# A blocked recurrent scan: reads, base rows, outputs and near products spread over steps 0 to 2, edge rows in six passes

## The diff under test

Step 0 of a block keeps behind its sum of squares only the two near products, which stood at the end of the block before (for block 6 they still stand there). The base rows of the next block and the reads of the second half come behind step 1, the near outputs and the outputs of the last block behind step 2. The cross products of the next block are spread over steps 1 to 6 instead of 0 to 6 (block 6 keeps its steps), with the pair of the second last block at the end. The edge rows of the second half are made and copied in step 2 instead of 1, and take six passes of TensorE instead of eight: one matmul takes both kinds for the first state. VectorE stores the near coefficients in step 1 (of block 6 in step 0).

```diff
-        SPAN = BLK - 1
+        SPAN = BLK - 2
+        EARLY_NEAR = (NB - 2,)
 
         def items(n):
...
             steps = [[] for _ in range(BLK)]
             if n == NB:
                 return steps
-            cross = [(k, x) for k in reversed(range(n)) for x in range(2)]
+            cross = [(k, x) for k in [n - 1, *reversed(range(n - 2)), *range(max(n - 2, 0), n - 1)] for x in range(2)]
             for i, (k, x) in enumerate(cross):
-                steps[i * SPAN // len(cross)].append(("cross", k, x))
-            for i, (k, x) in enumerate(cross):
+                at = BLK - 1 - SPAN + i * SPAN // len(cross) if n < NB - 1 else i * (SPAN + 1) // len(cross)
+                steps[at].append(("cross", k, x))
                 if k < n - 1:
-                    steps[min(i * SPAN // len(cross) + 1, BLK - 1)].append(("read", k, x))
-            steps[-1] += [("near", n, x) for x in range(2)]
+                    steps[at + 1].append(("read", k, x))
             return steps
...
                 for x in range(2):
                     read_rows(n, n - 1, x, SECOND)
+
+            def read_rest_out(n):
                 read_near_out(n - 1)
...
                 for x in range(2):
-                    for kind in range(2):
-                        i = kind if x == 0 else 1 - kind
-                        if h:
-                            pe.wait_ge(x_out, stored[n, "near", n, x])
-                            src = s.near[:, n % 2, x, i, :, :]
-                        else:
-                            pe.wait_ge(x_out, stored[n, "cross", n - 1, x])
-                            src = s.cross[:, n - 1, x, i, FIRST, :]
-                        at = 2 * P + (2 * x + kind) * HALF * BATCH
-                        ins = pe.matmul(wtb[:, at:at + HALF * BATCH].rearrange("p (t b) -> p t b", b=BATCH), pick[:, h, :], src,
-                                        start=True, stop=True, skip_group_check=True)
+                    if h:
+                        pe.wait_ge(x_out, stored[n, "near", n, x])
+                        src = s.near[:, n % 2, x, 0:2, :, :]
+                    else:
+                        pe.wait_ge(x_out, stored[n, "cross", n - 1, x])
+                        src = s.cross[:, n - 1, x, 0:2, FIRST, :]
+                    own = wtb[:, 2 * P + x * P:3 * P + x * P].rearrange("p (i t b) -> p i t b", i=2, b=BATCH)
+                    for into, kinds in ((own, src),) if x == 0 else ((own[:, 0:1], src[:, 1:2]), (own[:, 1:2], src[:, 0:1])):
+                        ins = pe.matmul(into, pick[:, h, :], kinds, start=True, stop=True, skip_group_check=True)
                 ins.then_inc(edge_made, 1)
...
             pe.wait_ge(cleared, 1)
-            for x in range(2):
-                product(0, "near", 0, x)
             start_rows(0).then_inc(acc_ready, 1)
...
-                    if t == 0:
+                    if t == 0 and n not in EARLY_NEAR:
+                        for x in range(2):
+                            product(n, "near", n, x)
+                    if t == 1:
+                        if n < NB - 1:
+                            start_rows(n + 1)
                         if n:
                             read_rest(n)
-                        if n < NB - 1:
-                            start_rows(n + 1)
-                    if t == 1:
+                    if t == 2:
                         if n == 0:
                             pe.wait_ge(picked, 1)
                         make_edge(n, 1)
+                        if n:
+                            read_rest_out(n)
...
-                    prepare(n, t, ("read", "cross"))
+                    prepare(n, t)
                     if t == BLK - 1 and n < NB - 1:
                         read_last(n + 1)
-                    prepare(n, t, ("near",))
+                    if t == BLK - 1 and n + 1 in EARLY_NEAR:
+                        for x in range(2):
+                            product(n + 1, "near", n + 1, x)
...
-                    if t == 1:
+                    if t == 2:
                         copy_edge(n, 1)
-                    if t == 1 and n:
+                    if t == 2 and n:
                         copy_outs(n - 1)
...
-            for x in range(2):
-                store_coefs(0, "near", 0, x)
...
-                    for it in work[t - 1] if t else items(n)[-1] if n else []:
+                    if t == (0 if n in EARLY_NEAR else 1):
+                        for x in range(2):
+                            store_coefs(n, "near", n, x)
+                    for it in work[t - 1] if t else []:
                         if it[0] != "read":
-                            store_coefs(n + 1 if t else n, *it)
+                            store_coefs(n + 1, *it)
```

More of the change, by code:

```diff
@@ L1253, in scan @@
         for n in range(NB):
[L1254 to L1258, removed]
+            order = [(n, "near", n, x) for x in range(2)] if n not in EARLY_NEAR else []
+            order += [(n + 1, *it) for step in items(n + 1) for it in step if it[0] != "read"]
+            order += [(n + 1, "near", n + 1, x) for x in range(2)] if n + 1 in EARLY_NEAR else []
+            for key in order:
+                ring_at[key] = len(ring_at)
+                stored[key] = len(ring_at)
         def turns(n, part):
@@ L1292, in read_out @@
                 return pe.matmul(outr[n % 2], s.wt[:, k, x, :], s.cross[:, k, x, KIND_O, :, :],
-                                 start=(k == max(0, n - 2) and x == 0), stop=True, skip_group_check=True)
+                                 start=(k == max(0, n - 3 if n > 2 else 0) and x == 0), stop=True, skip_group_check=True)
             def read_far(n, k, x):
@@ L1349, in make_edge, with prepare @@
                 for x in range(2):
-                    for kind in range(2):
-                        i = kind if x == 0 else 1 - kind
-                        if h:
-                            pe.wait_ge(x_out, stored[n, "near", n, x])
-                            src = s.near[:, n % 2, x, i, :, :]
-                        else:
-                            pe.wait_ge(x_out, stored[n, "cross", n - 1, x])
-                            src = s.cross[:, n - 1, x, i, FIRST, :]
-                        at = 2 * P + (2 * x + kind) * HALF * BATCH
-                        ins = pe.matmul(wtb[:, at:at + HALF * BATCH].rearrange("p (t b) -> p t b", b=BATCH), pick[:, h, :], src,
-                                        start=True, stop=True, skip_group_check=True)
+                    if h:
[7 more added lines that the diff above has]
+                        ins = pe.matmul(into, pick[:, h, :], kinds, start=True, stop=True, skip_group_check=True)
                 ins.then_inc(edge_made, 1)
-            def prepare(n, t, kinds):
+            def prepare(n, t):
                 for kind, k, x in items(n + 1)[t]:
-                    if kind not in kinds:
-                        continue
                     if kind == "read":
@@ L1369, in prepare @@
                     else:
-                        if kind == "cross" and 1 <= n < NB - 1 and k < n:
+                        if 1 <= n < NB - 1 and k < n:
                             pe.wait_ge(z_ready, n)
@@ L1495, in store_coefs @@
                 dve.wait_ge(x_done, q + 1)
-                if kind == "cross" and n >= 2 and k >= n - 2:
+                if kind == "cross" and n >= 2 and k == n - 2:
                     dve.wait_ge(rest_read, n - 1)
```

## The program it belongs to

```python
pred_fast = jnp.einsum('bq,bqv->bv', q_t, fH)
pred_slow = jnp.einsum('bq,bqv->bv', q_t, sH)
pred = (pred_fast + pred_slow) * 0.5
err = jnp.sum((v_t - pred) ** 2, axis=-1, keepdims=True)
surprise = jax.nn.sigmoid(err / (SURPRISE_TEMP + 1e-06))
sur_e = surprise[:, :, None]
kv = k_t[:, :, None] * v_t[:, None, :]
kpf = jnp.einsum('bk,bkv->bv', k_t, fH)
delta_fast = kv - k_t[:, :, None] * kpf[:, None, :]
af = af_t[:, :, None]
fH = af * fH + (1.0 - af) * (sur_e * delta_fast)
...
out_f = jnp.einsum('bq,bqv->bv', q_t, fH)
out_s = jnp.einsum('bq,bqv->bv', q_t, sH)
out_t = pw_t[:, 0:1] * out_f + pw_t[:, 1:2] * out_s + pw_t[:, 2:3] * nS
```

## Where the time went without the edit

| | |
|---|---|
| time, median of 3 runs | 1441.02 us (1440.94 to 1441.37) |
| profiled execution, its own time | 1440.57 us |
| its span | 1438.8 us |
| TensorE busy | 1261.4 us (88%) |
| VectorE busy | 956.3 us (66%) |
| ScalarE busy | 655.9 us (46%) |
| GpSimd busy | 185.6 us (13%) |
| first and last square of a step (L1541) | 808.5 and 973.9 us from the span's start |
| TensorE busy, 880 to 920 us | 37.76 of 40 us |

### Profiler output for the unedited kernel

How to read it: one execution, slowest core, us unless ns; L and a number is a source line. 1 busy time by engine, 2 the same in 40 slices (tenths; PEclk the granted TensorE clock), 3 DMA queues, 4 the chain that set the end, 5 groups by cost and what they waited for, 6 DMA issues and landing times. The chain is left out here.

```text
span 1438.8 us, 36575 instructions
## 1 busy us (share of the span) xinstructions
PE 1261.4 (88%) x14690; PEld 874.4 (61%) x14690; DVE 956.3 (66%) x2129; ACT 655.9 (46%) x1334; POOL 185.6 (13%) x228
## 2 busy tenths in 40 slices
PE   3589999999999999999579689981479999999997
PEld 2267777777777777777445467760445566655664
DVE  8466666666666766666569677767646666666665
ACT  3156666666566666666346312111234443444433
POOL 4232222222222222220000000100000000000000
PEclk9799999999999999999799889995579999999999
DMA  4443443443443334323200000000044344343342
GB/s 157 94 116 100 114 105 101 113 116 94 116 117 103 95 94 108 104 58 72 65 0 1 1 1 1 1 1 0 22 114 128 110 120 121 108 128 113 116 121 76
DMA packets 57013, 119.65 MB, mean 83 GB/s; under 512 B 14192, under 2 KB 27760, under 8 KB 56880
## 3 DMA queue, kind: packets, MB, share of 16 engines
q1 hardware_dynamic: 56880, 117.74, 29.9%
HBM read 74.94 MB, written 1.84 MB: 53 GB/s over the span
## 5 line engine op out<-in xcount | busy, mean ns | idle before, releaser
L474 DVE TENSOR_REDUCE mx<-bank 128x1 f32<-128x384 f32 (+1 forms) x512 | 283.3, 569 | 141.6 <-PE bank L601 141.0
L601 PE MATMUL bank<-kT,qblk 96*128 96x384 f16 (+1 forms) x512 | 171.6, 338 | 27.3 <-issue 22.7
L624 PE MATMUL bank<-qblk,kT 98*128 98x128 f16 (+1 forms) x1664 | 177.6, 219 | 9.2 <-ACT weights_room L382 6.8
L289 POOL TENSOR_TENSOR ctx<-rows_room,ctx 128x384 f16<-128x384 f32 (+1 forms) x128 | 121.3, 952 | 420.1 <-DVE ctx L463 413.1
L624 PEld LDWEIGHTS bank<-qblk,kT 98*128 98x128 f16 (+1 forms) x1664 | 125.2, 99 | 59.7 <-ACT qblk L387 9.6
L1902 ACT ACTIVATE hidh<-hid 128x512 f16<-128x512 f32 x96 | 60.4, 629 | 198.3 <-DVE hid L1945 198.3
L382 ACT ACTIVATE rows_room<-bank 128x384 f32<-128x384 f32 (+1 forms) x256 | 131.5, 516 | 38.7 <-PE bank L624 38.3
L382 ACT ACTIVATE weights_room<-bank 128x384 f32<-128x384 f32 (+1 forms) x256 | 129.8, 515 | 36.5 <-PE bank L624 35.7
L587 PE MATMUL bank<-wkvh,ctx 128*128 128x256 f16 (+1 forms) x832 | 144.4, 274 | 0.0
L468 DVE SCALAR_TENSOR_TENSOR kl<-bank,bk_scaled,kh 128x384 f16<-128x384 f32 (+1 forms) x128 | 80.7, 632 | 75.2 <-ACT kh L364 74.6
L581 PE MATMUL bank<-ctx,wkvh 128*128 128x384 f16 (+1 forms) x512 | 109.2, 335 | 9.0 <-POOL ctx L289 8.6
(11 more groups left out here) (290 smaller groups left out, 2148.7 us busy)
## 6 DMA issues: line engine op xcount, KB each, us to landing
rows_room<-in_ctxT_dram SPq DMA_DIRECT2D x32, 800.5 KB, 5.3
kT<-kh SPq DMA_DIRECT2D x256, 100.1 KB, 2.3
cw<-cw_rows SPq DMA_DIRECT2D x192, 128.0 KB, 2.6
kT<-kl SPq DMA_DIRECT2D x128, 100.1 KB, 2.5
wgu<-in_guT_dram SPq DMA_DIRECT2D x48, 256.0 KB, 2.7
wd<-in_downT_dram SPq DMA_DIRECT2D x48, 128.0 KB, 2.6
q_rows<-v SPq DMA_DIRECT2D x48, 32.0 KB, 1.8
ctx<-in_x_dram SPq DMA_DIRECT2D x1, 1024.0 KB, 6.0
```

Source lines behind the costliest of these rows:

```text
L289: pool.tensor_tensor(ctx_hl[u][1][:, j, c0:c0 + w], raw[:, j, c0:c0 + w], ctx_hl[u][0][:, j, c0:c0 + w], ALU.subtract).then_inc(ctx_low, 1)
L474: dve.tensor_reduce(mx[:, h, p, n:n + 1], score[n % 2][:, 0:COLS[n][1]], AX.X, ALU.max).then_inc(mx_done, 1)
L601: pe.matmul(score[n % 2][:, 0:w], qblk[u][0:STACK, g, :, :].rearrange("p h q -> p (h q)"), kT[u][0:STACK, g, c0:c0 + w], start=True, stop= ...
L624: ins = pe.matmul(keyed[n % 2][0:rows, s * P:(s + 1) * P], kT[u][:, g, m0:m0 + rows], qblk[u][:, g, :, :].rearrange("p h q -> p (h q)"), s ...
```

## A guess before measuring

Light blocks (0 to 3) bound by one step's chain, heavy blocks (4 to 6) by TensorE. Terms -1.2 - 0.3 - 0.4 - 0.7 - 0.6 + 0.7 = -2.5 us from 1441 give 1438.5 us, range 1435.3 to 1441.5 us.

## Timing with the edit

Slower: a run takes 1.5% more time than it did.

The changed kernel takes 1461.22 us (1459.34 to 1462.45), beside 1441.19 us for the kernel before, now the median of four runs: slower, ratio 1.0154, 95% interval 1.0129 to 1.0179. Its profiled execution took 1459.34 us, its span is 1457.6 us. From the first to the last sum of squares the scan takes 182.88 us (810.25 to 993.13) instead of 165.43 us (808.70 to 974.13), so 17.45 of the 18.8 us between the spans lie there. Another 1.55 us lie ahead of the first sum. The change itself shortens that stretch by about 0.5 us, so they come from stages that it doesn't touch.

The account below looks back on a forecast made before the run.

Parts of the forecast that it names:

- Step 0 of each block falls to about 1.9 us: Light blocks, step 0: with only near products left, the interval falls from 3.56 us (block 2) to about 1.9 us.
- Steps 1 and 2 take 2.2 and 2.4 us: Steps 0 to 2 take 6.5 instead of 7.13 us; blocks 1, 2: -0.6 us each; 0: -0.3; 3: -0.2.
- The strongest way to the other side: Blocks 4, 5 lose 1.1 and 0.65 us, light blocks gain half, late reads cost 0.5 us each: about 1444.5 us.
- block 5 lasts 24.38 us whatever the order: Heavy blocks 4 to 6: TensorE is nearly always issuing, so block 5 keeps its 24.38 us in any order.
- Blocks 4 and 5 lose 0.35 us each, block 6 nothing: Step 0 idles 1.1 us, partly offset by fewer stalls and shorter edge rows: +0.35 us each, block 6 zero.
- Block 7 gains 0.2 us: Last block: moving work from step 0 into steps 1 and 2 gives -0.2 us.
- Six passes instead of eight save 0.2 us an edge: Edge rows, 1.08 us for eight passes on TensorE, lose about 0.2 us each with six.
- The near stores no longer stand ahead of the first step, -0.7 us: Ahead of the scan's very first step: two near stores, 0.62 us, no longer stand there, -0.7 us.
- Ahead of blocks 1 and 2 the near products no longer hold back the turning of w, -0.3 us each: Before blocks 1 and 2: near products, slow at the lower clock, no longer delay turning w, -0.3 us each.

## Afterwards

### Why the prediction was wrong

The prediction was 1438.5 us, 2.5 us less than before; the kernel took 1461.2 us, ratio 1.0154 (1.0129 to 1.0179). The scan, put at about 168 us, took 165.43 us before (first to last sum of squares) and 182.88 us after.

**The main cause.** Two things of about equal size, and both in good part by way of TensorE's granted clock. First, within each step the reads now stand ahead of the cross products. TensorE waits for VectorE's store, up to 0.9 us at a time, with the product still to come ahead of the next sum of squares. With the products alone put back ahead of the reads the ratio fell from 1.0154 to 1.0077, and the scan in the traces from 182.88 to 172.78 us (165.43 before). Second, step 0 of a block is nearly empty, and steps 1 and 2 are full. With the second-half reads, base rows and outputs put back into step 0 the ratio fell to 1.0078 and the scan to 172.99 us, and with both undone to 1.0027 and 166.80 us. Their effects overlap: either alone gives back about 10 us of the scan, both together 16.1. Both open gaps on TensorE in the light blocks (0 to 3), and its clock drops to 1.2 GHz there: the mean granted clock of block 2 went from 0.97 to 0.73 of 2.4 GHz, and the block from 19.25 to 25.22 us. That the clock carries much of it is shown by work that nobody uses: put into the gaps of the changed kernel it brought the ratio from 1.0154 to 1.0084, and, with the products ahead of the reads again, from 1.0077 to 1.0025, block 2 then running 18.76 us at full clock. The rest of the loss is there at full clock too: in blocks 3 to 6, all at 1.00, the kernel with added work took 96.4 us with reads first and 93.5 us with products first, against 91.8 us before.

The Trainium skill, "TensorE: Matmul & The Clock Gate", Part 1, says that the array is throttled by default and that activity releases it. The trace agrees: more matmuls in the same stretch gave a higher granted clock, 0.84 to 1.00 in block 2, and a shorter kernel.

**Step by step.**

1. *Step 0 of each block falls to about 1.9 us.* Right: 3.56 us became 1.85 us in block 2.
2. *Steps 1 and 2 take 2.2 and 2.4 us, so blocks 0 to 3, where TensorE has time to spare, gain.* This step failed. They took 4.01 and 3.23 us in block 2. The work was priced at full clock; in the changed kernel it runs at 1.2 GHz there (near products 1.63 us instead of 0.90). In the kernel whose gaps were filled and whose products came first, the two steps took 2.06 and 2.76 us, and steps 0 to 2 together 6.68 us, against 6.5 forecast and 7.13 before. So in block 2 the mechanism held at full clock, and the clock was the missing term. In block 3, forecast to gain 0.2 us, it gave next to nothing even then: steps 0 to 2 took 7.22 us in that kernel and 7.26 before, and in the changed kernel the block lost 3.1 us. Block 0 gained 0.28 us, for a forecast of 0.3, but by luck: its steps 0 to 2 took 6.30 us instead of 6.14, and the gain lies in later steps. The kernel before already showed 0.69 and 0.74 in blocks 0 and 1 and 0.97 in block 2, so the low clock was there to be seen right ahead of block 2.
3. *The strongest way to the other side* was put at 1444.5 us, from idle time in blocks 4 and 5 and late reads in step 7. It named neither the clock nor the order within a step. The order stands in the diff: the loop that appended all products first and then all reads became one loop that appends the read of the step before ahead of the products. The prediction held that block 5 lasts 24.38 us whatever the order. Done alone in the kernel before, the new order cost 0.38% (0.16 to 0.59), with blocks 3 to 5 longer by 1.7, 1.5 and 1.2 us at full clock.
4. *Blocks 4 and 5 lose 0.35 us each, block 6 nothing.* They lost 1.9, 1.0 and 2.1 us. In blocks 4 and 5 most of that is the order within a step: with products ahead of reads the two took 22.35 and 24.46 us against 21.64 and 24.38 before, so 0.7 and 0.1 us remain. In block 6 it is the clock, 0.94: with unused work in the gaps, reads still first, the block ran at full clock and took 26.51 us against 28.19, and the order alone, in the kernel before, left it at 26.11 us (26.10 before).
5. *Block 7 gains 0.2 us.* It lost 2.7 us, and this is shown by the trace alone. Edge rows, near outputs and outputs of the last block now stand in step 2, ahead of the turning of w, and run at the low clock. TensorE's timeline of the changed kernel, block 7, steps 2 and 3:

```profile
980.83 0.40 PE L1389 MATMUL bank<-sqe,ones 128*128 128x16 f32 x2 [1.12 <-DVE sqe L1543]
981.07 1.12 PE L1361 MATMUL bank<-room,pick 128*128 128x128 f32 x6
981.98 1.06 PE L1331 MATMUL bank<-room 128*128 128x64 f32 x4
982.83 1.17 PE L1293 MATMUL bank<-room 128*128 128x128 f32 x4
983.79 0.64 PE L1308 MATMUL bank<-ident,rows_room 128*128 128x128 f32 x2
984.22 0.45 PE L1389 MATMUL bank<-sqe,ones 128*128 128x16 f32 x2
```

   The step takes 3.39 us here and took 1.69 us, at full clock, in the kernel before. With the reads, base rows and outputs back in step 0 the block took 14.5 us instead of 16.6.

6. *Six passes instead of eight save 0.2 us an edge.* The edge itself shrank from 1.08 to 0.86 us. Six passes alone, in the kernel before, saved 0.21 to 0.22 us in step 6 of blocks 3 to 6 and nothing in steps 1 and 2 together, so half of the edges pay. Over the whole kernel that can't be told from noise: 1.0013, 0.9997 to 1.0030.
7. *The near stores no longer stand ahead of the first step, -0.7 us.* Right in kind, and smaller; the row it goes by has 0.62 us. In the traces, from VectorE's long clearing of `rows_room` (3.47 us) to the first square it is 4.75 us in the changed kernel (805.26 to 810.01) and was 5.29 us (803.19 to 808.48), so 0.54 us are saved. The other kernels with and without this part of the change repeat these two lengths to 0.01 us. The total hides it, because the stages ahead move by more than that from one profiled execution to the next.
8. *Ahead of blocks 1 and 2 the near products no longer hold back the turning of w, -0.3 us each.* Right, and more: the last steps of blocks 0 and 1 went from 3.40 and 3.40 us to 3.19 and 2.64. But the last steps of blocks 2 to 5 grew, from 2.64, 2.92, 3.06 and 3.20 us to 3.26, 3.25, 3.70 and 4.24. With the products ahead of the reads they took 2.78, 2.78, 2.79 and 3.43.

Left open: which of reads, base rows and outputs empties step 0 most (only all three were moved together), and what the last 0.27% (0.04 to 0.50) is made of once both causes are undone. In the traces the scan is then 1.37 us longer than before, 0.1% of the kernel.

### What to carry to other kernels

Where TensorE's granted clock is below 1 in parts of a stretch, a schedule that spreads its work evenly in time and leaves gaps must be priced twice, at both clocks: unused work in the gaps is the test that tells the clock from the order. When a list of work items is rebuilt, compare the order within each slot too: independent work should stay between a producer's store and the read that waits for it. Work moved behind another step must fit there at the low clock as well, above all in a last block that has nothing else to keep TensorE busy.

### What the runs showed that was not expected

The clock was low without any long idle time. Block 2 of the changed kernel begins after an idle 1.07 us and its first products run at 1.2 GHz; no idle time of TensorE that the timeline lists in this block is above 1.08 us, and by the modelled times it was busy 21.58 of 25.22 us, at a mean clock of 0.73. In the kernel before, the longest idle time in block 2 is 0.44 us and the clock 0.97. Added work can shorten a kernel: 68 instructions more, and a ratio of 1.0084 instead of 1.0154.

With the product last in step 6, GpSimd's scaling of `z`, which waits for it, starts 0.6 us later relative to the next sum of squares. Timeline, block 4, step 7, of the kernel before and then of the changed one:

```profile
906.06 3.04 POOL L1480 TENSOR_TENSOR z<-z,dec 128x640 f32<-128x640 f32 x2 [18.99 <-PE bank L1273]
...
907.43 0.25 DVE L1566 TENSOR_TENSOR rows_room<-rows,sig 128x64 f32<-128x64 f32 x1 [0.86 <-ACT sig L1458]
```

```profile
919.35 3.04 POOL L1484 TENSOR_TENSOR z<-z,dec 128x640 f32<-128x640 f32 x2 [20.57 <-PE bank L1274]
...
920.07 0.90 DVE L1571 TENSOR_TENSOR rows_room<-rows,sig 128x64 f32<-128x64 f32 x1 [0.21 <-ACT sig L1462]
...
921.80 0.67 DVE L1536 TENSOR_TENSOR rows<-edge,rows_room 128x64 f32<-128x64 f32 x1 [0.83 <-ACT rows L1433]
```

The scaling is two GpSimd instructions of 1.54 us each, back to back. VectorE's two operations here, which mostly take 0.22 to 0.23 us elsewhere, each end 0.08 us behind the GpSimd instruction that runs when they start: at 920.97 and 922.47 us, behind 920.89 and 922.39. In the kernel before, the first of them starts just ahead of such an end and takes 0.25 us, and the second takes 0.50 us and ends 0.09 us behind the other one. The step to the next block takes 3.70 instead of 3.06 us. With the products ahead of the reads one operation is still stretched, the row to 1.08 us, and the step takes 2.79 us. So in these traces what counts is where GpSimd's instructions end, and how many of VectorE's operations meet them. How much of the step this costs was not tested by itself.
